# A vision tower on one core: the second shared block is multiplied ahead of the second expert stage

## The chip, the core and the metric

The kernel runs on one core of a Trainium2 chip. A core has five engines with queues of their own: TensorE (PE, matrix products), VectorE (DVE), ScalarE (ACT), GpSimd (POOL) and SyncE (SP, which here only issues DMAs). They run side by side and wait for one another through semaphores. The metric is the device time of one execution in microseconds (us); lower is better.

## The reference, cut to what matters

The program takes 32 images, cuts them into patches, embeds them (1184 tokens of 256 numbers) and sends them through two layers of attention and experts. The change touches the last step, the second layer's experts:

```python
logits = hidden @ router_w.T
top_vals, top_idx = jax.lax.top_k(logits, K)        # K = 1 of 16 experts
...
routed_in = hidden[None, :, :] * scores.T[:, :, None]
gate_up = jnp.einsum('nth,nhf->ntf', routed_in, gate_up_proj)
gate, up = jnp.split(gate_up, 2, axis=-1)
routed_out = jnp.einsum('ntf,nfh->nth', up * jax.nn.silu(gate), down_proj)
expert_sum = routed_out.sum(axis=0)
shared = jax.nn.silu(hidden @ shared_gate_w.T) * (hidden @ shared_up_w.T) @ shared_down_w.T
return (shared + expert_sum).reshape(b, s, h)
```

Each token goes to one of 16 experts, and every token also goes through a shared layer of width 1024. Both results are added to the token: h = h + shared + experts.

## The kernel before, in words

The tokens stand in ten tiles of 128 (the last has 32) in `h`, the normalised ones in `xn`, and turned ones in `xT`. The code of each engine is written out as one program per engine, so the order on each engine is the order of the source; nothing is scheduled by a planner.

The shared layer runs in three blocks of tokens, `BLOCKS`: 0 and 1 of 512 tokens, 2 of 160. `shared_block(bl)` on TensorE first makes the hidden layer, eight times a gate product and an up product into PSUM banks; ScalarE takes the gate (`silus`, line 1051), VectorE multiplies it with the up product (`shared_hidden`, line 1531) into `sT`. Then TensorE makes the output products, one token tile after the other, and VectorE adds each to `h` (`shared_out`, line 1539, which raises `sho_taken`). Every product is recorded under the helper's line 1570, every transposition under line 1581.

The routed experts run on tokens sorted by expert. GpSimd scatters the rows of `xn` into a DRAM buffer `sorted_x` (line 655). SP loads one tile of 128 sorted rows after the other (line 541); TensorE turns them, multiplies with the tile's expert and multiplies out, 25 tiles in a written-out software pipeline; VectorE copies each result (line 1470) and GpSimd stores it to `sorted_y` (line 666). When all 25 are stored, GpSimd gathers the rows back into token order, into `xn`, by ten indirect DMAs (line 677). VectorE waits for each and adds it to `h` (line 1557); `experts_done` counts these ten adds. SP waits for `experts_done` to reach ten, and then stores tile after tile of `h` to `out` (line 563), each when `sho_taken` says that its shared output is in it too:

```python
sp.wait_ge(experts_done, NT)
for t in range(NT):
    sp.wait_ge(sho_taken, t + 1)
    sp.dma_start(flat[P * t:P * t + m, :], h[0:m, t, :]).then_inc(stored, 16)
```

Before the change, block 0 stands ahead of the experts on all engines, and blocks 1 and 2 behind them. On VectorE the ten adds of gathered rows stand between the hidden products of block 1 and its output adds.

Of the kernel before, what the change touches and what calls it, by code (L numbers as in the profile page):

```python
# [56 lines left out]
def pipelined(engine, n, *stages):  # L57

    longest = max(delay for _, delay in stages)

    def step(at, r=None):

        for f, delay in stages:
            i = at - delay
            if r is not None:
                f(r * 2 + i, i % 2, r + i // 2)
            elif 0 <= i < n:
                f(i, i % 2, i // 2)  # L70

    first = (longest + 3) // 2
    for at in range(2 * first):
        step(at)
    with engine.Fori(first, n // 2) as r:
        step(0, r)
        step(1, r)
    for at in range(2 * (n // 2), n + longest):
        step(at)
# [12 lines left out]
def vit_tower(nc, a, out):  # L92
    ctx = ExitStack()
    with ctx:
# [205 lines left out]
        def bank(b, n=1):  # L300
            return psum[:, 512 * b:512 * (b + n)]
# [74 lines left out]
        def arrived(engine, name, n=None):  # L376
            engine.wait_ge(load_sem[name], 16 * (len(loads[name]) if n is None else n))
# [340 lines left out]
        def _(act):  # L718
# [148 lines left out]
            def scale_keys(v):  # L867
                which, cs, bl = QK[v]
                if which:
                    c0, n = BLOCKS[bl]  # L870
                    act.wait_ge(k_norm, sum(w for w, _, _ in QK[0:v + 1]))
                    seq = kn[:, cs[0]:cs[-1] + 1, :, c0 // B:(c0 + n) // B]
                    if len(cs) == 1:
                        seq = seq.rearrange("p c b n -> p (c b) n")
                    act.activation(seq, seq, ACT.Identity, scale=k_w[:, 0:1], bias=k_b[:, 0:1]).then_inc(khead_ready, 1)
# [169 lines left out]
            def silus(bl):  # L1045
                n = BLOCKS[bl][1]
                for v in range(bl * (SF // P), (bl + 1) * (SF // P)):
                    act.wait_ge(shg_mm, v + 1)
                    if v >= 2:
                        act.wait_ge(sT_ready, v - 1)  # L1050
                    act.activation(sg[:, v % 2, 0:n], bank(v % 2)[:, 0:n], ACT.Silu).then_inc(silu_ready, 1)  # L1051

            silus(0)

            def xfront1(i, s, k):
                act.wait_ge(rows_mm[1], i + 2)
                act.activation(rowsT[1][:, s], bank(0)[:, 0:KC * P].rearrange("p (k n) -> p k n", k=KC), ACT.Copy)\
                   .then_inc(rowsT_ready[1], 1)
# [10 lines left out]
                   .then_inc(hidT_ready[1], 1)  # L1069

            pipelined(act, NT1, (xfront1, 0), (xback1, 2), (xsilu1, 1))
            silus(1)
            silus(2)


# [1 line left out]
        def _(dve):  # L1077
# [388 lines left out]
            def take_y(l):  # L1466
                def body(i, s, k):
                    dve.wait_ge(y_mm[l], i + 2)
                    dve.wait_ge(y_stored[l][s], k * 16)
                    dve.tensor_copy(rows_out[l][:, s, :], bank(6)[:, 0:ED]).then_inc(y_ready[l], 1)  # L1470
                return body
# [51 lines left out]
            def shared_hidden(bl):  # L1523
                n = BLOCKS[bl][1]
                if bl:
                    dve.wait_ge(sho_mm, 4 * bl)
                for f in range(SF // P):
                    v = bl * (SF // P) + f
                    dve.wait_ge(silu_ready, v + 1)
                    dve.wait_ge(shu_mm, v + 1)  # L1530
                    dve.tensor_tensor(out=sT[:, f, 0:n], in0=bank(2 + v % 2)[:, 0:n], in1=sg[:, v % 2, 0:n],  # L1531
                                      op=ALU.mult).then_inc(sT_ready, 1)

            def shared_out(bl):
                c0, n = BLOCKS[bl]
                for t in range(c0 // P, (c0 + n + P - 1) // P):
                    m = min(P, TOK - t * P)
                    dve.wait_ge(sho_mm, t + 1)
                    dve.tensor_tensor(out=h[0:m, t, :], in0=h[0:m, t, :], in1=bank(4 + t % 4)[0:m, 0:ED], op=ALU.add)\
                       .then_inc(sho_taken, 1)  # L1540

            shared_hidden(0)
            shared_out(0)

            def take_hid1(i, s, k):
                dve.wait_ge(hidT_mm[1], i)
                dve.wait_ge(silu1, i + 1)
                dve.tensor_tensor(out=hid[1][:, s, FF1:2 * FF1], in0=bank(2 + s)[:, FF1:2 * FF1], in1=hid[1][:, s, 0:FF1],  # L1548
                                  op=ALU.mult).then_inc(hid_ready[1], 1)

            pipelined(dve, NT1, (take_hid1, 1), (take_y(1), 3))
            shared_hidden(1)
            dve.wait_ge(sho_taken, 4)
            for t in range(NT):
                m = P if t < NT - 1 else B
                dve.wait_ge(gathered[t], 2 * 16)
                dve.tensor_tensor(out=h[0:m, t, :], in0=h[0:m, t, :], in1=xn[0:m, t, :], op=ALU.add)\
                   .then_inc(experts_done, 1)
            dve.wait_ge(experts_done, NT)
            shared_out(1)  # L1560
            shared_hidden(2)
            shared_out(2)


# [1 line left out]
        def _(pe):  # L1566
            def product(dst, terms):

                for n, (l, r) in enumerate(terms):
                    last = pe.matmul(dst, l, r, start=n == 0, stop=n == len(terms) - 1)  # L1570
                return last
# [11 lines left out]
            def prep_step(n):  # L1583
# [11 lines left out]
                if what in ("v", "b1"):  # L1595
                    u = 5 if what == "v" else 4
                    pe.wait_ge(k_norm if QK[u][0] else q_norm, sum(w == QK[u][0] for w, _, _ in QK[0:u + 1]))
# [153 lines left out]
            def queries_keys(v0, v1):  # L1751
                for v in range(v0, v1):
                    which, cs, bl = QK[v]
                    c0, n = BLOCKS[bl]
                    pe.wait_ge(xT_ready, (c0 + n + P - 1) // P)
                    if v >= 6:
                        u = v - 6
                        pe.wait_ge(k_norm if QK[u][0] else q_norm, sum(w == QK[u][0] for w, _, _ in QK[0:u + 1]))
                    w = kT if which else qT
                    for i, c in enumerate(cs):  # L1760
                        last = product(bank(2 + v % 6)[:, n * i:n * i + n],
                                       [(w[:, k, P * c:P * c + P], xT[:, k, c0:c0 + n]) for k in range(KC)])
                    last.then_inc(qk_mm, 1)
# [288 lines left out]
            def shared_block(bl):  # L2052
                c0, n = BLOCKS[bl]
                for f in range(SF // P):
                    v = bl * (SF // P) + f
                    if v >= 2:
                        pe.wait_ge(silu_ready, v - 1)
                    product(bank(v % 2)[:, 0:n], [(gT[:, k, P * f:P * f + P], xT[:, k, c0:c0 + n]) for k in range(KC)])\
                        .then_inc(shg_mm, 1)
                    if v >= 2:  # L2060
                        pe.wait_ge(sT_ready, v - 1)
                    product(bank(2 + v % 2)[:, 0:n], [(upT[:, k, P * f:P * f + P], xT[:, k, c0:c0 + n])
                                                      for k in range(KC)]).then_inc(shu_mm, 1)
                pe.wait_ge(sT_ready, (bl + 1) * (SF // P))
                pe.wait_ge(slots_ready, 2)
                for t in range(c0 // P, (c0 + n + P - 1) // P):
                    m = min(P, TOK - t * P)
                    if t >= 4:
                        pe.wait_ge(sho_taken, t - 3)
                    product(bank(4 + t % 4)[0:m, 0:ED], [(sT[:, f, P * t - c0:P * t - c0 + m], dT[:, f, :])  # L2070
                                                         for f in range(SF // P)]).then_inc(sho_mm, 1)

            shared_block(0)
            pe.wait_ge(sho_taken, 4)
            arrived(pe, "gate_up")
            arrived(pe, "down")

# [20 lines left out]

            unrolled(NT1, (expert_of(1, "hidden"), 1), (expert_of(1, "out"), 3), (turn_rows(1), 0), (hidden1, 1), (turn_hidden1, 2), (out1, 3))
            pe.wait_ge(y_ready[1], NT1)  # L2100
            shared_block(1)
            shared_block(2)


# [16 lines left out]
```

## Time and profile before

| what | us |
|---|---|
| plain runs, median of 3 (lowest, highest) | 687.72 (687.22, 687.77) |
| the profiled execution | 692.83 |
| its span, first to last instruction | 691.2 |
| TensorE busy in the span | 602.4 (87%) |
| VectorE, ScalarE, GpSimd busy | 245.4, 253.0, 120.7 |

The profiled execution is 5.1 us longer than the median of the plain runs. Busy shares are means over a program of many stages; what the change touches lies behind 505 us of the span. Times of rows are us from the span's start. In rows, "out<-in" names what is written and what is read; most tiles of the kernel lie in one buffer, `arena`, and carry its name. A product of 32-bit numbers leaves two records in the trace, so x64 is 32 products.

### The profile page before, as it was taken

Reading aid. Unit: us, or ns where it says so; the run is one execution under the profiler, and the core shown is the slowest. Engines: PE = TensorE matmul, PEld = TensorE weight load, DVE = VectorE, ACT = ScalarE, POOL = GpSimd, SP = SyncE. Lnnn points to the kernel's source line nnn. Section 1 sums busy time; section 2 is a strip of 40 time slices with the busy share of each in tenths; the row PEclk is TensorE's granted clock in tenths of the full one; section 3 lists DMA queues with packets and bytes.
Section 4 is the critical chain, followed back from the end, with each engine's and each line's share of the span. In section 5 each row is a group of like instructions: output and inputs, shape, how many; then the busy total and the mean of one; then the engine's idle time right before and its main releaser. Section 6 shows DMA issues by size and latency. Waiting matters only on the chain.

```text
span 691.2 us, 11071 instructions
## 1 busy us (share of the span) xinstructions
PE 602.4 (87%) x3490; PEld 418.9 (61%) x3491; DVE 245.4 (35%) x649; ACT 253.0 (37%) x662; POOL 120.7 (17%) x205
## 2 busy tenths in 40 slices
PE   3798978999846999999984787878899999998998
PEld 2686447888634567777663545546744756664486
DVE  4467245566242122222222143765331022222231
ACT  0364773445211332223320367871541033331101
POOL 1100124331005000000006301320032011114200
PEclk9899987999755999999996698997599999999999
DMA  9869845322742101001005890000072022222110
GB/s 209 201 200 327 289 167 183 57 43 51 200 133 91 34 32 30 30 30 34 27 15 151 291 380 12 1 0 0 1 230 99 11 74 84 92 75 69 34 58 14
DMA packets 68826, 70.17 MB, mean 102 GB/s; under 512 B 25857, under 2 KB 58607, under 8 KB 68754
## 3 DMA queue, kind: packets, MB, share of 16 engines
q1 hardware_dynamic: 64072, 57.55, 27.5%
q0 software_dynamic: 3872, 10.36, 4.4%
q10 hardware_dynamic: 842, 1.71, 1.1%
q8 instruction: 26, 0.43, 0.3%
q14 instruction: 14, 0.11, 0.1%
HBM read 51.61 MB, written 17.99 MB: 101 GB/s over the span
## 4 chain that ended last, share of the span: by engine, by line
PE 71%; ACT 8%; issue 7%; DVE 7%; POOL 3%; DMA 3%; SPq 0%; POOLq 0%; ACTq 0%; DVEq 0%
PE psum L1570 49%; PE psum L1581 11%; PE psum L1797 3%; PE psum L1835 2%; DMA arena<-in_x 2%; PE psum L1812 2%; POOL arena L708 1%; POOL sorted_x L655 1%; PE psum L2010 1%; PE psum L1676 1%; ACT xT L810 1%; DVE xn L1200 1%; DVE stats L1205 1%; PE psum L1770 1%; ACT L733 1%
## 5 line engine op out<-in xcount | busy, mean ns | idle before, releaser
L1570 PE MATMUL psum<-arena 128*128 (+2 forms) x848 | 259.9, 455 | 13.2 <-DMA arena<-in_L_tok_b_proj 6.1
L1570 PEld LDWEIGHTS psum<-arena 128*128 128x128 f32 (+1 forms) x848 | 159.0, 196 | 80.7 <-issue 59.1
L1581 PE MATMUL psum<-ident,arena 128*128 128x128 f32 (+2 forms) x647 | 103.3, 294 | 37.2 <-issue 9.4
L1581 PEld LDWEIGHTS psum<-ident,arena 128*128 128x128 f32 (+2 forms) x647 | 80.1, 152 | 71.0 <-issue 38.4
L1570 PE MATMUL psum<-xT,arena 128*128 128x512 f32 (+1 forms) x240 | 82.7, 501 | 0.5 <-DVE arena L1470 0.5
L1570 PEld LDWEIGHTS psum<-xT,arena 128*128 128x128 f32 x240 | 42.0, 193 | 39.6 <-issue 38.4
L666 POOL DMA_DIRECT2D sorted_y<-arena x42 | 22.8, 544 | 231.8 <-DVE arena L1470 231.8
L1464 DVE COPY arena<-psum 128x512 f32<-128x512 f32 x34 | 23.5, 692 | 64.9 <-PE psum L1570 64.9
L976 ACT ACTIVATE arena<-psum,b1T 128x128 f32<-128x128 f32 x136 | 36.9, 382 | 19.4 <-PE psum L1581 19.4
L967 ACT ACTIVATE arena<-psum 128x256 f32<-128x256 f32 x17 | 6.5, 383 | 87.3 <-PE psum L1581 87.3
L1470 DVE COPY arena<-psum 128x256 f32<-128x256 f32 x42 | 17.6, 419 | 54.8 <-PE psum L1570 54.8
L1051 ACT ACTIVATE arena<-psum 128x512 f32<-128x512 f32 (+1 forms) x24 | 12.0, 500 | 68.4 <-PE psum L1570 68.4
L655 POOL DMA_INDIRECT sorted_x<-xn,slot x20 | 19.4, 971 | 97.8 <-DVEq L1445 92.3
L1581 PE MATMUL psum<-ident,xn 128*128 128x128 f32 x80 | 18.8, 367 | 16.3 <-DVE xn L1200 12.3
L1548 DVE TENSOR_TENSOR arena<-psum,arena 128x256 f32<-128x256 f32 x25 | 10.6, 425 | 57.7 <-ACT arena L1063 57.7
L1531 DVE TENSOR_TENSOR arena<-psum,arena 128x512 f32<-128x512 f32 (+1 forms) x24 | 13.7, 569 | 47.9 <-PE psum L1570 47.7
L632 POOL TENSOR_TENSOR arena<-arena,k_of 128x296 f32<-128x296 f32 x32 | 21.3, 686 | 36.2 <-PE psum L1812 35.2
L1581 PEld LDWEIGHTS psum<-ident,xn 128*128 128x128 f32 x80 | 12.7, 197 | 21.5 <-DVE xn L1200 10.3
L1676 PE MATMUL psum<-arena 128*128 128x256 f32 x108 | 24.4, 380 | 0.5 <-issue 0.5
L1068 ACT ACTIVATE arena<-psum 128x256 f32<-128x256 f32 x25 | 9.6, 383 | 39.8 <-PE psum L1581 39.8
L1676 PEld LDWEIGHTS psum<-arena 128*128 128x128 f32 x108 | 20.1, 190 | 3.4 <-issue 0.9
L810 ACT ACTIVATE xT<-psum 128x256 f32<-128x256 f32 x40 | 14.5, 383 | 20.2 <-PE psum L1581 19.8
(198 smaller groups left out, 698.9 us busy)
## 6 DMA issues: line engine op xcount, KB each, us to landing
arena<-in_L_ffn_w SPq DMA_DIRECT2D x16, 1024.0 KB, 9.2
arena<-in_L_ffn_gate_up_proj SPq DMA_DIRECT2D x16, 512.0 KB, 9.8
arena<-sorted_x SPq DMA_DIRECT2D x42, 128.0 KB, 2.0
sorted_y<-arena POOLq DMA_DIRECT2D x42, 128.0 KB, 2.0
sorted_x<-arena SPq DMA_DIRECT2D x5, 1024.0 KB, 8.8
arena<-in_L_ffn_down_proj SPq DMA_DIRECT2D x8, 512.0 KB, 8.5
arena<-in_x SPq DMA_DIRECT2D x12, 192.0 KB, 14.2
contexts<-arena SPq DMA_DIRECT2D x16, 128.0 KB, 1.7
```

The costliest lines, as they stand in the source:

```text
L632: pool.tensor_tensor(out=k_ring[i % 2][:, c], in0=kn[:, c, 2 * i:2 * i + 2, :].rearrange("p j (o n) -> p j o n", o=1) .broadcast_to((P, 2, ...
L655: pool.indirect_dma_start(out=sorted_x[l], out_offset=bass.IndirectOffsetOnAxis(ap=slot[0:n, l, t:t + 1].bitcast(U32), axis=0), in_=xn[0:n ...
L666: pool.dma_start(ys[:, bass.ds(i, 1), :], rows_out[l][:, s:s + 1, :]).then_inc(y_stored[l][s], 16)
L810: act.activation(xT[:, :, P * t:P * t + P], bank(t % (3 if n >= 2 else 2))[:, 0:KC * P].rearrange("p (k n) -> p k n", k=KC), ACT.Copy).the ...
L976: act.activation(hidT[0][:, s, c, :], bank(4, 2)[:, P * c:P * c + P], ACT.Gelu, bias=b1f[:, bass.ds(e * (FF0 // P) + c, 1)]).then_inc(hidT ...
L1464: dve.tensor_copy(hid[0][:, s, 512 * half:512 * half + 512], bank(2 + half)).then_inc(hid_ready[0], 1)
L1470: dve.tensor_copy(rows_out[l][:, s, :], bank(6)[:, 0:ED]).then_inc(y_ready[l], 1)
L1570: last = pe.matmul(dst, l, r, start=n == 0, stop=n == len(terms) - 1)
L1581: return pe.transpose(dst, src, ident[0:ident_n, 0:ident_n])
L1676: last = pe.matmul(bank(2 + t % G)[:, 0:ED], patchT[:, PC * t + f, :], wg_proj[:, f, :], start=f == 0, stop=f == PC - 1)
L1797: last = pe.matmul(bank(6)[64 * half:64 * half + S, P * j:P * j + P], image[:, k, 2 * i + j, 0:S], vT[:, k, P * half:P * half + P], start= ...
L1812: last = pe.matmul(bank(half)[64 * j:64 * j + 64, 4 * S * c:4 * S * c + 4 * S], qn_flat[r, at:at + QP], k_ring[i % 2][r, c, j, :, :], star ...
```

## The change

Block 1 moves ahead of the expert stage, on TensorE, ScalarE and VectorE; block 2 stays behind it. On VectorE the adds of gathered rows now follow the hidden products of block 2, and wait for all eight output adds of blocks 0 and 1. TensorE waits for the same eight before the experts.

```diff
@@ scalar @@
             silus(0)
+            silus(1)
...
             pipelined(act, NT1, (xfront1, 0), (xback1, 2), (xsilu1, 1))
-            silus(1)
             silus(2)
@@ vector @@
             shared_hidden(0)
             shared_out(0)
+            shared_hidden(1)
+            shared_out(1)
...
             pipelined(dve, NT1, (take_hid1, 1), (take_y(1), 3))
-            shared_hidden(1)
-            dve.wait_ge(sho_taken, 4)
+            shared_hidden(2)
+            dve.wait_ge(sho_taken, 8)
             for t in range(NT):
                 m = P if t < NT - 1 else B
                 dve.wait_ge(gathered[t], 2 * 16)
                 dve.tensor_tensor(out=h[0:m, t, :], in0=h[0:m, t, :], in1=xn[0:m, t, :], op=ALU.add)\
                    .then_inc(experts_done, 1)
             dve.wait_ge(experts_done, NT)
-            shared_out(1)
-            shared_hidden(2)
             shared_out(2)
@@ tensor @@
             shared_block(0)
-            pe.wait_ge(sho_taken, 4)
+            shared_block(1)
+            pe.wait_ge(sho_taken, 8)
             arrived(pe, "gate_up")
             arrived(pe, "down")
...
             pe.wait_ge(y_ready[1], NT1)
-            shared_block(1)
             shared_block(2)
```

TensorE before, from the last hidden products of block 0 to the first of the experts (`xT` is what the hidden layers read, `ident` marks a transposition, `tile_e` the number of a tile's expert):

```order
L1570 MATMUL psum<-xT,arena 128x512 [waits sT_ready]
L1570 MATMUL psum<-xT,arena 128x512
L1570 MATMUL psum<-arena 128x256 [waits slots_ready,sT_ready]
L1570 MATMUL psum<-arena 128x256 x31
L1581 MATMUL psum<-ident,arena 128x128 [waits rows_loaded10,ld_down,rowsT_ready1,ld_gate_up,sho_taken]
```

The same place on TensorE now, and its place behind block 1's hidden products:

```order
L1570 MATMUL psum<-arena 128x256 [waits slots_ready,sT_ready]
L1570 MATMUL psum<-arena 128x256 x31
L1570 MATMUL psum<-xT,arena 128x512 [waits silu_ready]
...
L1570 MATMUL psum<-arena 128x256 [waits sho_taken]
L1570 MATMUL psum<-arena 128x256 x7
L1581 MATMUL psum<-ident,arena 128x128 [waits rows_loaded10,ld_down,rowsT_ready1,ld_gate_up,sho_taken]
```

The first transposition of expert rows, with its waits for rows, weights and output adds, stands behind two blocks instead of one.

VectorE at the end of the program, the difference from the experts' last copies on (L1531 hidden products, L1557 and L1559 the adds of gathered rows before and now, L1539 the output adds):

```order
 L1470 COPY arena<-psum 128x256 x3
-L1531 TENSOR_TENSOR arena<-psum,arena 128x512 x8
-L1557 TENSOR_TENSOR h<-h,xn 128x256 x9
-L1557 TENSOR_TENSOR h<-h,xn 32x256
-L1539 TENSOR_TENSOR h<-h,psum 128x256 x4
 L1531 TENSOR_TENSOR arena<-psum,arena 128x160 x8
+L1559 TENSOR_TENSOR h<-h,xn 128x256 x9
+L1559 TENSOR_TENSOR h<-h,xn 32x256
 L1539 TENSOR_TENSOR h<-h,psum 128x256
 L1539 TENSOR_TENSOR h<-h,psum 32x256
```

Behind the experts VectorE keeps only block 2, with the ten adds of gathered rows between its hidden products and its two output adds. The orders of SP and GpSimd are the same in both kernels.

## Rows read from the trace of the kernel before

**Rows 1.** The page: the span, and the chain that ended last by engine.

```profile
span 691.2 us, 11071 instructions
...
PE 71%; ACT 8%; issue 7%; DVE 7%; POOL 3%; DMA 3%; SPq 0%; POOLq 0%; ACTq 0%; DVEq 0%
```

**Rows 2.** The chain in order of time, 507 to 691.2: start, length, what.

```profile
507.06 27.58 PE psum L1570 x64
...
534.73 0.70 DVE arena L1531
...
535.48 14.10 PE psum L1570 x64
...
549.60 0.43 DVE h L1539
...
550.07 0.45 PE psum L1581 x2
...
629.69 27.75 PE psum L1570 x64
...
658.28 22.79 PE psum L1570 x128
...
688.85 0.03 issue
```

**Rows 3.** Stretches: busy PE, PEld, DVE, ACT, POOL; granted clock, DMA share, GB/s.

```profile
620.00:630.00 10.00, 8.25 (x31) 4.78 (x30) 2.41 (x7) 1.77 (x6) 2.23 (x5) 1.00 0.15 52
630.00:640.00 10.00, 10.00 (x24) 4.37 (x23) 1.38 (x2) 1.79 (x3) 6.48 (x8) 1.00 0.27 79
...
680.00:691.20 11.20, 8.35 (x40) 5.44 (x38) 1.48 (x4) 0.30 (x1) 0.00 (x0) 1.00 0.05 15
```

**Rows 4.** GpSimd in order of time: start, length, operation, idle time before it.

```profile
629.93 0.54 POOL L666 DMA_DIRECT2D sorted_y<-arena  x1 [0.95 <-DVE arena L1470]
632.17 1.03 POOL L677 DMA_INDIRECT xn<-sorted_y,slot  x1 [1.70 <-DMA sorted_y<-arena]
...
642.27 0.95 POOL L677 DMA_INDIRECT xn<-sorted_y,slot  x1 [0.30 <-issue]
643.52 0.87 POOL L677 DMA_INDIRECT xn<-sorted_y,slot  x1 [0.30 <-issue]
```

**Rows 5.** Line 677, the ten gathers of the second layer.

```profile
L677 POOL DMA_INDIRECT xn<-sorted_y,slot x10: 872/946/1027, 632.2 to 643.5; - x10
...
DMA to landing us min/median/max: 2.3/2.8/2.8
```

**Rows 6.** Line 1557 and VectorE's timeline: the ten adds.

```profile
L1557 DVE TENSOR_TENSOR h<-h,xn x10: 404/418/420, 658.1 to 661.2; 128x256 f32<-128x256 f32 x9, 32x256 f32<-32x256 f32 x1
...
658.14 3.42 DVE L1557 TENSOR_TENSOR h<-h,xn 128x256 f32<-128x256 f32 x10
```

**Rows 7.** Line 563, stores of the output: the first five, the last three.

```profile
L563 SPq DMA_DIRECT2D out<-h x5: 349/440/454, 661.6 to 663.4; - x5
...
DMA to landing us min/median/max: 1.8/1.9/1.9
...
L563 SPq DMA_DIRECT2D out<-h x3: 330/333/333, 672.8 to 689.3; - x3
...
DMA to landing us min/median/max: 1.5/1.7/1.7
```

**Rows 8.** TensorE in order of time, block 1's output products, idle time before.

```profile
658.28 14.08 PE L1570 MATMUL psum<-arena 128*128 128x256 f32 x64 [0.85 <-DVE arena L1531]
```

**Rows 9.** Line 541, the first load of sorted rows in the second layer.

```profile
L541 SPq DMA_DIRECT2D arena<-sorted_x x1: 346/346/346, 525.0 to 525.0; - x1
...
DMA to landing us min/median/max: 2.0/2.0/2.0
```

**Rows 10.** Line 677, the ten gathers of the first layer.

```profile
L677 POOL DMA_INDIRECT xn<-sorted_y,slot x10: 876/946/1040, 369.5 to 380.8; - x10
...
DMA to landing us min/median/max: 2.4/2.8/5.6
```

## The prediction

> **What bounds the kernel now.** I read the page first: the span is 691.2 us, and the chain that ended last is 71% TensorE [rows 1]. Then I went to the stage that the diff touches, everything behind 500 us, and read the chain of waits there [rows 2]. The reader is to see TensorE work with only short breaks from 507.06 us to 688.85 us: shared block 0 (27.58 us of hidden layers, 14.10 us of output products), the expert tiles from 550.07 to 629.69, block 1, block 2. Its breaks are a DVE product of 0.70 us between the two halves of a block, 0.43 us in front of the experts, and the drain of the experts, where TensorE is busy 8.25 of 10 us [rows 2, 3]. The granted clock is 1.00, the 2.4 GHz level, in every one of these stretches [rows 3].
>
> Beside this chain stands a second one that begins when the last expert tile is stored. GpSimd issues that store at 629.93, gathers the rows back in ten indirect DMAs from 632.17 to 643.52, one every 1.25 us [rows 4], and each lands 2.8 us after its issue, the last (32 rows) after 2.3 [rows 5]. VectorE adds them to h in ten instructions, which here wait in its queue behind the products of block 1 and run only at 658.14, in 3.42 us [rows 6]. Then SP may store: five stores leave from 661.6 to 663.4, the others as their output tile comes free, the last at 689.3 [rows 7]. All of that has 42.67 us of block 1 (629.69 to 658.28 + 14.08 = 672.36) and 16.49 us of block 2 (to 688.85) over it [rows 2, 8]. So the second chain costs nothing today, and behind the last product only 688.85 to 691.2 = 2.35 us stand open: one add, one store.
>
> **What the change does, step by step.** No instruction of size is added or removed; 42.6 us of TensorE work move from behind the experts to ahead of them.
>
> On TensorE the same breaks stay. Block 0's output half is followed by block 1 without a wait, as block 1's by block 2 before (128 records in one piece from 658.28, [rows 2]); the break of 0.85 us inside block 1 [rows 8] moves with it; the 0.43 us wait for the adds now follows block 1; the drain of the experts is as long and is followed by block 2. Block 0 takes 507.06 to 549.57 = 42.51 us, block 1 42.67 [rows 2, 8]. I take 42.6 for the shift S; the two differ by 0.16, which is the whole of what I concede here. TensorE's last product then still ends near 688.8. Saving on TensorE: nothing.
>
> In front nothing is gained either: the first row tile of the experts is issued at 525.02 and lands 2.0 us later [rows 9], and TensorE wants it at 550.07 [rows 2]; 23 us of slack become 66.
>
> ScalarE and VectorE issue the same instructions; eight Silu and eight products with four adds come earlier. VectorE's order at the end matters: block 2's eight products, then the ten adds that wait for the gathers, then block 2's two output adds, which wait for all ten. What is queued behind the waiting add is therefore the last two output adds, and SP's ten stores wait for the same ten adds. SP's and GpSimd's own orders are unchanged; their waits end later.
>
> The second chain moves by S and keeps its length, while its cover shrinks from 59.2 to 16.5 us:
> - the last gather is issued at 643.52 + 42.6 = 686.12 and lands 2.3 later, at 688.42 [rows 4, 5]. The ninth lands at 642.27 + 42.6 + 2.8 = 687.67, and its add is over by then;
> - the tenth add takes 0.40 to 0.42 us [rows 6], with some 0.05 to start: done at 688.9. This is the moment at which TensorE ends anyway, so up to here the cover just holds;
> - now SP issues ten stores in a row instead of one. In the five that ran in a row the starts lie (663.4 − 661.6)/4 = 0.45 us apart, so the tenth starts 9 × 0.45 = 4.07 us after the first, at about 693.0 [rows 7]. The two output adds of block 2 are done by 689.8, before SP reaches their tiles;
> - from the start of the last store to the end of the span there are 691.2 − 689.3 = 1.9 us [rows 1, 7]. End: 694.9.
>
> Sum: 694.9 − 691.2 = **+3.7 us**, nearly all of it nine issues of SP that had stood under block 1 and block 2. The profiled execution, 692.83 us (691.2 and 1.63 around it), would become 696.5. The plain runs have a median of 687.72, 5.1 less than the profiled one; the stage in question runs at full clock in the profile, so I put the same 3.7 on the median: **691.4 us**.
>
> Bounds of the two uncertain terms. Ten stores in a row do not occur in this trace. From below: a store on its own occupies SP for 0.33 us [rows 7], and nine of these are 2.97, which gives +2.6. From above: a store on its own lands after 1.5 to 1.7 us, one of five in a row after 1.8 to 1.9, so up to 0.4 is lost to the others; with twice as many in a row I allow 1 us, which gives +4.7. I keep 0.45, the measured pitch of five. The gather's landing: below, 2.3 as now; above, 5.6, the longest in the first layer's gather, which ran beside weight loads [rows 10]; that would add 3.3. No load is open here, so I keep 2.3.
>
> The Trainium skill, DMA: Bandwidth & Descriptors, section "Issuing engines are not separate DMA queues", says that the sequencer's time to initiate a DMA is usually small relative to the DMA itself. With that page's fabric ceiling of 435 GB/s (Specifications) a store of 128 KB would take 0.30 us by estimate, and nine of them 2.7 us, for +2.3. Here the row speaks against it: one issue occupies SP for 0.44 us when five stand in a row [rows 7], so I go by issues.
>
> **Rivals.**
> 1. *The ten stores or the last gather run into a queue.* For it: the 5.6 us landing [rows 10]. Against it: the same ten gathers in this stage all land in 2.3 to 2.8 [rows 5]. Price 3.3 us on top: 694.7.
> 2. *Not slower: the expert stage waits in plain runs for something that loads late, and block 1 covers it.* Its place is the wait of TensorE's first transposition of expert rows for row tile, gate/up and down weights. Every microsecond that these come later than 550 us in the run without profile is won, up to S; it decides from 3.7 us on. For it: plain runs differ from the profiled one by 5.1 us, so not all is alike. Against it: rows land 23 us early here [rows 9]. With 4 us of such a wait 687.4, with 6 us 685.4.
> 3. *Covered after all.* The gathers run faster than in the profile, the ten adds are over some microseconds before TensorE's last product, and only a part of the stores stands behind it. It counts as no change from 691.4 − 689.1 = 2.3 us sooner on; at 2.5 us sooner the time is 688.9. Against it: both gathers of the trace run at the same pitch, ten in 11.3 us from the first start to the last [rows 5, 10], with and without loads beside them, so I see nothing that would speed them.
> 4. *The clock.* After the drain of the experts block 2 follows, with narrow products. If it fell to the 1.2 GHz level, 16.5 us would become about 33: near 704. Against it: block 1 after the same drain, and block 2 itself, ran at 1.00 [rows 3].
>
> **How the numbers follow.** Forecast (+2.6 to +4.9, the two terms' bounds with 0.2 for S above) 0.84; rival 1 0.05; rival 2 0.04; rival 3 0.05; rival 4 0.02. A difference of 0.2%, 1.4 us, is about what a measurement of this kernel can tell from no change. Slower by more than that (above 689.1): forecast, rivals 1 and 4, less a little of the forecast's low end, 0.89. Within it (686.3 to 689.1): rival 3, a part of rival 2 and that low end, 0.08. Faster: 0.03. The range takes the forecast's own 690.3 to 692.6 and reaches down to the upper edge of rival 3 and up into rival 1: 689.4 to 693.6.
>
> **What would show it.** In the profile of the changed kernel: expert rows start near 592.7 instead of 550.1; first and last gather issues near 674.8 and 686.1; the ten gathered adds no longer in one piece of 3.42 us but one every 1.25 us, the last ending near 688.9; ten stores in a row, 0.45 us apart, from about 688.9; TensorE's last product still near 688.8; the end of the chain made of DMA and SP, not of TensorE. Wrong would be: a first store well before 688 (cover kept), a pitch of stores near 0.33 or above 0.55, a landing of the last gather above 3 us, or an expert stage shorter than 79.6 us.

## The result and the profile after

Measured beside each other, the changed kernel takes 693.21 us (median of 17 runs, 688.44 to 697.17) and the kernel before 689.74 us (17 runs, 686.31 to 691.85). The ratio is 1.0053, with a 95% interval of 1.0029 to 1.0077: **slower by 3.7 us**, between 2.0 and 5.3. The three runs that stood ahead of the prediction were at the fast end of what the kernel before does, so both absolute times lie some 2 us above the forecast's 687.72 and 691.4, and the measured 693.21 is near the upper end of the range (693.6). The step between the two kernels is the one forecast.

Single runs of either kernel scatter by some microseconds, and much of that arises in front of the edit: in the eleven profiles of this study, whose code is the same up to block 0, the first product of block 0 starts anywhere from 497.55 to 506.91 us. So I count a **stage**, from that first product in TensorE's timeline to the end of the span, which is free of it. Before, the product starts at 506.91 and the stage is 691.2 − 506.91 = 184.3 us:

```profile
506.91 27.71 PE L1570 MATMUL psum<-xT,arena 128*128 128x512 f32 x64
```

(The expectations for the first four kernels counted from the chain's 507.06 [rows 2], 0.15 us less.)

TensorE's timeline of the changed kernel: start, length, line, operation, number of records, idle time before it and who ended it.

```profile
499.69 27.71 PE L1570 MATMUL psum<-xT,arena 128*128 128x512 f32 x64
528.26 14.08 PE L1570 MATMUL psum<-arena 128*128 128x256 f32 x64 [0.85 <-DVE arena L1531]
542.17 27.63 PE L1570 MATMUL psum<-xT,arena 128*128 128x512 f32 x64
570.66 14.08 PE L1570 MATMUL psum<-arena 128*128 128x256 f32 x64 [0.85 <-DVE arena L1531]
...
664.85 8.96 PE L1570 MATMUL psum<-xT,arena 128*128 128x160 f32 x64 [0.52 <-DVE arena L1470]
674.29 7.29 PE L1570 MATMUL psum<-arena 128*128 128x256 f32 x32 [0.49 <-DVE arena L1531]
```

Blocks 0 and 1 stand side by side with the same length and the same 0.85 us break that block 1 had behind the experts [rows 8]. TensorE ends at 681.58, which is 181.9 of the stage; before it was 688.85 − 506.91 = 181.9 as well. The span ends at 688.0, so the stage is 188.3: **+4.0 us, all of it behind TensorE's last product**. GpSimd and VectorE show what leads up to it, in the same form:

```profile
667.32 1.03 POOL L677 DMA_INDIRECT xn<-sorted_y,slot  x1 [1.70 <-DMA sorted_y<-arena]
...
674.93 1.14 POOL L677 DMA_INDIRECT xn<-sorted_y,slot  x1 [0.30 <-issue]
...
678.87 0.87 POOL L677 DMA_INDIRECT xn<-sorted_y,slot  x1 [0.30 <-issue]
```

```profile
674.16 1.75 DVE L1559 TENSOR_TENSOR h<-h,xn 128x256 f32<-128x256 f32 x5
676.45 0.43 DVE L1559 TENSOR_TENSOR h<-h,xn 128x256 f32<-128x256 f32 x1 [0.54 <-DMA xn<-sorted_y,slot]
...
681.23 0.41 DVE L1559 TENSOR_TENSOR h<-h,xn 32x256 f32<-32x256 f32 x1 [0.48 <-DMA xn<-sorted_y,slot]
```

The ten adds were one piece of 3.42 us before [rows 6]. Now five run in one piece behind block 2's hidden products, the other five wait each for its gather, and the last is done at 681.64, within 0.1 us of TensorE's last product. Then come the stores (line 563, all ten), and the last steps of the chain that ended last are no longer TensorE's. The view of that chain stops with VectorE's last instructions, at 682.4; the stores stand behind it.

```profile
L563 SPq DMA_DIRECT2D out<-h x10: 348/446/453, 681.7 to 686.0; - x10
...
DMA to landing us min/median/max: 1.6/1.9/1.9
```

```profile
678.87 2.33 DMA xn<-sorted_y,slot
681.20 0.02 issue
681.23 0.43 DVE h L1559
```

Where before five stores left early and the others one by one [rows 7], all ten leave in a row, (686.0 − 681.7)/9 = 0.48 us apart, and the span ends 2.0 us after the last has started.

At the end of the program (line 94) two more rows matter below. GpSimd's queue closes with a long instruction, DRAIN, and SP goes on past its wait for the stores with a branch. Here the drain ends at 670.5 + 16.0 = 686.5, 1.1 us ahead of SP's branch:

```profile
L94 POOLq DRAIN  x1: 16008/16008/16008, 670.5 to 670.5; - x1
...
L94 SPq COMPARE_BRANCH  x1: 38/38/38, 687.6 to 687.6; - x1
```

### The profile page after: what moved, and what is told of

Read it like the earlier page. It is cut to its first block, busy times and chain, and to the rows that moved or that the text cites. A ratio compares the mean times of both kernels' runs of the same rounds, so it can differ in the third digit from the quotient of the medians.

```text
span 688.0 us, 11071 instructions
## 1 busy us (share of the span) xinstructions
PE 597.4 (87%) x3490; PEld 414.1 (60%) x3491; DVE 247.7 (36%) x649; ACT 252.6 (37%) x662; POOL 121.1 (18%) x205
## 4 chain that ended last, share of the span: by engine, by line
PE 69%; issue 8%; ACT 7%; DVE 6%; POOL 4%; DMA 3%; SPq 0%; POOLq 0%; ACTq 0%; DVEq 0%
PE psum L1570 47%; PE psum L1581 11%; PE psum L1797 3%; PE psum L1835 2%; DMA arena<-in_x 2%; PE psum L1812 2%; POOL arena L708 1%; POOL sorted_x L655 1%; PE psum L2010 1%; POOL xn L677 1%; PE psum L1676 1%; ACT xT L810 1%; PE psum L1770 1%; DVE h L1185 1%; ACT L733 1%
## 5 line engine op out<-in xcount | busy, mean ns | idle before, releaser
L1581 PE MATMUL psum<-ident,arena 128*128 128x128 f32 (+2 forms) x647 | 100.8, 289 | 35.7 <-issue 9.7
L1581 PEld LDWEIGHTS psum<-ident,arena 128*128 128x128 f32 (+2 forms) x647 | 78.2, 149 | 69.3 <-issue 38.7
L1531 DVE TENSOR_TENSOR arena<-psum,arena 128x512 f32<-128x512 f32 (+1 forms) x24 | 13.7, 569 | 47.9 <-PE psum L1570 47.7
```

The lines of the kernel that those rows point to most:

```text
L1581: return pe.transpose(dst, src, ident[0:ident_n, 0:ident_n])
```

## The experiments

Each kernel is timed beside the kernel before on the same chip; the ratio is to that. The stage is read from each kernel's own profile, one per kernel. A step of 1 us is 0.15%, and the intervals of the ratios reach 0.3 to 0.4% to either side, so the timing alone doesn't show steps of that size; they are read from the stages. How far a stage repeats can be seen from TensorE's last product: in the nine kernels that leave TensorE's work as it was before or after the change, or move a part of block 1 back, it ends 181.9 to 182.1 us into the stage.

### Stores that follow the adds

```diff
-            sp.wait_ge(experts_done, NT)
             flat = out.rearrange("b n e -> (b n) e")
             for t in range(NT):
+                sp.wait_ge(experts_done, t + 1)
                 sp.wait_ge(sho_taken, t + 1)
```

> The changed kernel, with SP waiting for one gathered add per tile instead of for all ten. The stage is counted from the first product of block 0 to the end of the span: 184.1 us in the kernel before, 188.2 in the changed one. Theory (nine extra store issues in a row at the end are the loss): eight stores leave one every 1.25 us between the gathers, only tiles 8 and 9 are left behind the last add; the stage falls by 3.5 us to 184.7, the time to within 0.1% of the kernel before (ratio 1.000 to 1.002). Rival (the loss is the last gather itself and the adds behind it, the stores come for nothing once data are there): the stage stays above 187.5 and the ratio at 1.005. Rival 2 (stores beside gathers share the sixteen DMA engines): gathers land later than 2.3 to 3.5 us, and less than 2 us come back.

Measured: ratio 1.0049 (1.0017 to 1.0081). The first product of block 0 starts at 497.55 and the span ends at 684.8: stage 187.25, only 1.1 us below the changed kernel. The theory as stated failed. By these two numbers the first rival (187.5 or more, ratio 1.005) does nearly as well as the second, so the rows have to decide. They are line 677's gathers in this kernel, and the last instructions of SP and GpSimd:

```profile
L677 POOL DMA_INDIRECT xn<-sorted_y,slot x10: 923/949/1119, 665.3 to 676.9; - x10
...
DMA to landing us min/median/max: 2.7/3.1/3.9
...
L94 POOLq DRAIN  x1: 16060/16060/16060, 668.5 to 668.5; - x1
...
L94 SPq COMPARE_BRANCH  x1: 38/38/38, 683.0 to 683.0; - x1
```

Two things took the gain. Gathers beside stores land after 2.7 to 3.9 us in place of 2.3 to 3.5, so that the last add ends at 680.47, 182.9 of the stage and 1.0 later than in the changed kernel, as rival 2 expected; where on their way gathers and stores meet, no run shows. And the stores are through at 683.0, as SP's branch shows, yet the span goes on to 684.8. In the changed kernel it ends 0.4 us behind that branch; by that measure some 1.4 us are lost here to something else. What ends there is a drain in GpSimd's queue, 668.5 + 16.06 = 684.56. Its length says nothing, since it begins while gathers are still being issued; its end does. It ends 6.75 us behind the end of the last gather issue (676.89 + 0.92). The same holds before: 635.4 + 15.8 = 651.2, which is 6.8 behind 643.52 + 0.87 [rows 4], and nobody waited for it there:

```profile
L94 POOLq DRAIN  x1: 15805/15805/15805, 635.4 to 635.4; - x1
```

### 288 tokens behind the experts

```diff
+SHARED = [(0, 512), (512, 384), (896, TOK - 896)]
...
-            pe.wait_ge(sho_taken, 8)
+            pe.wait_ge(sho_taken, 7)
```

(The shared layer's loops take `SHARED` for `BLOCKS`, and VectorE's two waits are adapted.)

> The changed kernel with blocks of 512, 384 and 288 tokens: 896 tokens ahead of the experts, 288 behind, some 26 us of TensorE work as cover instead of 16.5. Theory (the gathers, adds and stores need about 21 us of cover, and all of them fit under 26): the stage returns to 184.1 to 184.6 us and the time to the kernel before (ratio 0.999 to 1.002), though three quarters of the work stay moved. Rival (the loss grows with the work moved ahead): 3/4 of the loss, stage 187.1, ratio 1.004.

Measured: ratio 0.9993 (0.9963 to 1.0023); from 500.93 to 685.2 the stage is 184.27, as before. Line numbers of this kernel are shifted by one:

```profile
655.70 15.79 PE L1571 MATMUL psum<-xT,arena 128*128 128x288 f32 x64 [0.52 <-DVE arena L1471]
672.11 10.74 PE L1571 MATMUL psum<-arena 128*128 128x256 f32 x48 [0.62 <-DVE arena L1532]
```

```profile
671.97 3.42 DVE L1560 TENSOR_TENSOR h<-h,xn 128x256 f32<-128x256 f32 x10
```

With 27 us of TensorE over the gathers the ten adds run in one piece again, 7.5 us ahead of TensorE's end. Moving three quarters of the work costs nothing: as long as the cover is longer than the chain, the loss does not grow with the work moved.

### Ten stores last, in the order of before

```diff
-                sp.wait_ge(sho_taken, t + 1)
+                sp.wait_ge(sho_taken, NT)
```

> The kernel before with its order unchanged, but SP holds all ten stores until the last shared output is added. This measures ten stores in a row by themselves: the gathers and adds stay under block 1. Theory: nine more issues at 0.45 to 0.48 us, stage 184.1 + 4.2 = 188.3, ratio 1.006. Rival (gathers and adds make the loss): stage 184.1, ratio 1.000.

Measured: ratio 1.008 (1.005 to 1.011); from 503.42 to 692.3 the stage is 188.9, +4.6.

```profile
L563 SPq DMA_DIRECT2D out<-h x10: 348/446/453, 686.0 to 690.3; - x10
...
DMA to landing us min/median/max: 1.6/1.9/1.9
```

The stores alone, with gathers, adds and GpSimd's drain long over, cost as much as the whole change and 0.6 us more: here they start when the last output add is done, 182.6 us into the stage, in the changed kernel at 182.0. That makes them sufficient; the stores that follow the adds and the two stores alone, below, show that they are not the only thing that holds the end.

### The same ten stores on two queues

```diff
@@ sync @@
+                if t % 2:
+                    continue
-                sp.wait_ge(sho_taken, t + 1)
+                sp.wait_ge(sho_taken, NT)
@@ scalar, at its end @@
+            act.wait_ge(experts_done, NT)
+            act.wait_ge(sho_taken, NT)
...
+            for t in range(1, NT, 2):
...
+                act.dma_start(flat[P * t:P * t + m, :], h[0:m, t, :]).then_inc(stored, 16)
```

> The kernel before with all ten stores held to the end, as in e3_before_ten_stores_last (stage 188.9), but every second one issued by ScalarE's queue. Theory (SP's issues, 0.44 to 0.48 us each in a row, set the pace): two queues issue side by side, the last store starts 2.1 us earlier, stage 186.8, ratio to the kernel before 1.004. Rival (the sixteen DMA engines or what feeds them set the pace, 128 KB in 0.45 us): issues on both queues stretch to about 0.9 us each, stage 188.5 or more, ratio 1.006 to 1.008.

Measured: ratio 1.0075 (1.0044 to 1.0105); from 501.79 to 689.9 the stage is 188.1, 0.8 below one queue. The stores of either queue:

```profile
L565 SPq DMA_DIRECT2D out<-h x5: 349/444/730, 684.3 to 686.3; - x5
...
DMA to landing us min/median/max: 1.8/2.5/3.0
```

```profile
L1081 ACTq DMA_DIRECT2D out<-h x5: 397/475/741, 684.3 to 686.3; - x5
...
DMA to landing us min/median/max: 2.1/2.7/3.1
```

All ten are issued within 2.0 us after the first, less than half of 4.3, and 2.3 us sooner than by SP alone, as the theory expected; yet most of that comes back as longer landings, nearer to the rival, and the stage lies between the two. On one queue every store lands 1.6 to 1.9 us after its issue, so nothing piles up behind the issues. On two queues the landings grow from 1.8 to 3.1 us and the issues to 0.74: there the transfers set the pace. The DMA rate, in 40 slices, for one queue (4.5 us from 686.8) and for two (4 us from 685):

```profile
GB/s 155 355 337 255 128 300 355 300 146 228 382 328 201 146 328 337 310 100 291 346 346 146 173 364 346 228 137 337 319 319 128 255 346 346 192 173 346 355 273 100
```

```profile
GB/s 0 51 266 348 348 318 359 359 338 318 318 328 369 338 359 328 338 349 297 317 399 379 318 338 328 318 328 358 358 338 349 348 297 297 236 317 297 297 134 51
```

One queue dips below 150 GB/s between stores and moves 264 GB/s in the mean of that window; two fill the dips, at some 340. By estimate from these rates, the 1.21 MB of the ten stores take 4.6 us at 264 GB/s and 3.6 at 340; of that 1.0 us, 0.8 shows in the stage. So the pitch of 0.48 us on one queue is not the fastest that the transfers can go. What sets it, SP's issuing or something else in that one queue, no run here separates.

### Only two stores

```diff
                 m = min(P, TOK - t * P)
+                if t < 8:
+                    continue
                 sp.wait_ge(sho_taken, t + 1)
...
-            sp.wait_ge(stored, 16 * NT)
+            sp.wait_ge(stored, 16 * 2)
```

> The changed kernel, with the stores of tiles 0 to 7 left out, so that only tiles 8 and 9 reach the output; it measures what the tail costs with two stores instead of ten and gathers undisturbed. With the kernel before at a stage of 184.3: if the nine issues are all of the loss, the last store starts at 182.8, the stage is 184.8 and the ratio 1.000 to 1.001. Rival (a second floor: GpSimd's closing drain ends 6.8 us behind the end of its last gather issue in every profile so far, and the program ends only after it): stage 187.0, ratio 1.004, although the stores are done by 184.6.

Measured: ratio 1.007 (1.0034 to 1.0107); from 503.57 to 690.8 the stage is 187.2, as the rival said.

```profile
L565 SPq DMA_DIRECT2D out<-h x2: 349/386/422, 686.2 to 686.6; - x2
...
L94 POOLq DRAIN  x1: 15992/15992/15992, 674.5 to 674.5; - x1
...
L94 SPq COMPARE_BRANCH  x1: 38/38/38, 688.2 to 688.2; - x1
```

SP has its two stores confirmed at 688.2; GpSimd's drain ends at 674.5 + 15.99 = 690.5, and the span at 690.8. Without eight of the ten stores 2.9 of the 4.0 us remain. The late gathers are thus paid for in two places: through the stores, which end the program in the changed kernel, and through this drain, which ends 1.1 us ahead of them there.

### Nothing behind the experts

```diff
             shared_block(0)
             shared_block(1)
-            pe.wait_ge(sho_taken, 8)
+            shared_block(2)
+            pe.wait_ge(sho_taken, NT)
...
-            shared_block(2)
```

(Likewise on ScalarE and VectorE.)

> The changed kernel with block 2 ahead of the experts as well, so that nothing of TensorE lies over the gathers. The stage is counted from the first product of block 0 to the end of the span (184.3 us before, 188.3 changed). Theory (the end is tied to the last expert tile, by gathers, adds and ten stores, and no longer to TensorE): the last expert tile comes 16.3 us later and everything behind it keeps its length, stage 204.6. Rival (TensorE still sets the end, within a few us): 188 to 192.

Measured in one run: 710.84 us, span 709.2; from 504.58 the stage is 204.6, to the tenth what the theory gives.

```profile
L677 POOL DMA_INDIRECT xn<-sorted_y,slot x10: 867/947/1027, 688.7 to 700.1; - x10
```

```profile
L563 SPq DMA_DIRECT2D out<-h x10: 349/445/452, 702.9 to 707.2; - x10
```

The first gather starts 184.1 us into the stage, 16.5 later than in the changed kernel, and the stage is 16.3 longer. Once the cover is used up, each further microsecond of it that is taken away is a microsecond of time.

### What GpSimd's closing drain hangs on

```diff
-                for t in range(NT):
+                for t in range(NT - 1 if l else 0, NT):
...
-                dve.wait_ge(gathered[t], 2 * 16)
+                if t == NT - 1:
+                    dve.wait_ge(gathered[t], 2 * 16)
```

> The changed kernel with nine of the ten closing gathers left out (only the 32 rows of tile 9 are gathered; the other nine adds take what stands in xn). Stage before 184.3 us, changed 188.3. Theory of the chain (gathers, adds, stores): with one gather the adds are done some 4 us before TensorE's last product, the stores follow the output adds, the stage is back at 184.3. On GpSimd's closing drain: if it is a fixed time behind the last gather issue, it ends 6.8 us after that issue's end, as in all profiles with ten; if it works off a backlog that the ten gathers leave, it ends much sooner, 1 to 3 us behind.

```diff
             gather(1)
+            pool.wait_ge(gathered[NT - 1], 2 * 16)
+            pool.memset(warm[:], 0.0)
```

> The changed kernel, in which GpSimd waits until its last gather has landed and then clears a small unused tile before its program ends. Stage changed 188.3 us. If the closing drain runs from the last gather (fixed, or a backlog), it ends 6.8 us behind the end of the last gather issue as before, at 186.8 of the stage, and the stage stays 188.3. If it runs from GpSimd's last instruction, it ends 6.8 us behind the clearing, near 188.4, and the stage grows to about 188.7.

Each of the two ran once (688.66 and 694.16 us, the kernel before 686.56). With one gather the stage is 687.0 − 502.75 = 184.25, as without the change. The adds run in one piece again and are over at 680.63, 4.0 us ahead of TensorE's last product, and the stores start before that product ends:

```profile
677.21 3.42 DVE L1560 TENSOR_TENSOR h<-h,xn 128x256 f32<-128x256 f32 x10
```

```profile
680.66 4.78 SPq L563 DMA_DIRECT2D out<-h  x10
```

So the chain of gathers, adds and stores is confirmed from another side. The drain of that kernel, and GpSimd's last instruction:

```profile
L94 POOLq DRAIN  x1: 7192/7192/7192, 670.2 to 670.2; - x1
...
670.38 0.92 POOL L677 DMA_INDIRECT xn<-sorted_y,slot  x1 [1.70 <-DMA sorted_y<-arena]
```

It ends 677.39 − 671.30 = 6.1 us behind, nearly as with ten, so a backlog of ten gathers is not what it works off. With the clearing behind the gathers:

```profile
L94 POOLq DRAIN  x1: 6892/6892/6892, 685.4 to 685.4; - x1
...
L94 SPq COMPARE_BRANCH  x1: 38/38/38, 691.8 to 691.8; - x1
...
685.40 0.10 POOL L716 MEMSET warm<- 128x1 f32 x1 [1.50 <-DMA xn<-sorted_y,slot]
```

It ends at 692.29, 6.8 us behind the clearing, and the stage grows to 692.5 − 503.71 = 188.8. (0.2 of the 0.5 us are not the drain's: the stores, too, are through 0.2 us later in the stage, 691.8 − 503.71 = 188.1 for 187.9.) In both kinds that were tried, a gather's issue and a clearing, the drain counts from GpSimd's last instruction. What it does in that time no run shows.

### Finer waits on TensorE, in the order of before

```diff
-                pe.wait_ge(sT_ready, (bl + 1) * (SF // P))
...
+                if bl:
+                    pe.wait_ge(y_ready[1], NT1)
...
+                    for f in range(SF // P):
+                        if t == c0 // P:
+                            pe.wait_ge(sT_ready, bl * (SF // P) + f + 1)
+                        last = pe.matmul(bank(4 + t % 4)[0:m, 0:ED], sT[:, f, P * t - c0:P * t - c0 + m], dT[:, f, :],
+                                         start=f == 0, stop=f == SF // P - 1)
...
-            pe.wait_ge(sho_taken, 4)
...
+                if i == 0:
+                    pe.wait_ge(sho_taken, 4)
...
-            pe.wait_ge(y_ready[1], NT1)
```

> The kernel before with TensorE's waits put where the data are first needed: each output product of a block's first tile waits for its own slice of the hidden layer instead of for the last slice; the wait for block 0's adds moves to the first transposition of expert hidden rows, the wait for the last expert copy to the output half of block 1. Theory (in this stage the end is set by TensorE and its breaks): breaks of 0.85, 0.85, 0.49, 0.43 and 0.5 us go, the stage shrinks by 2.6 to 3.1 us to 181.0 to 181.5, the ratio is 0.9955. Rival (the breaks come back one instruction later, as the last slice is late anyway or weight loads wait with the products): less than 1 us, ratio 0.999.

Measured: 682.68 us, ratio 0.9895 (0.986 to 0.9929), faster than both kernels. From 504.69 to 684.6 the stage is 179.9, 4.4 below before, where 2.6 to 3.1 were expected. TensorE's timeline:

```profile
504.69 27.71 PE L1570 MATMUL psum<-xT,arena 128*128 128x512 f32 x64
532.24 13.98 PE L2074 MATMUL psum<-arena 128*128 128x256 f32 x64
...
625.05 27.63 PE L1570 MATMUL psum<-xT,arena 128*128 128x512 f32 x64
652.52 13.98 PE L2074 MATMUL psum<-arena 128*128 128x256 f32 x64
666.33 8.86 PE L1570 MATMUL psum<-xT,arena 128*128 128x160 f32 x64
675.02 7.19 PE L2074 MATMUL psum<-arena 128*128 128x256 f32 x32
```

Every break between the halves of a block is gone. From the first hidden product of block 1 to its first output product it is 27.47 us, 28.59 before (629.69 to 658.28 [rows 2]): 1.12 us for a break that showed as 0.85. Read in the same way, block 0 gives 1.02 and block 2 0.65 us, and the stretch with the two waits around the experts 1.40: 4.2 us for breaks whose rows add up to 3.1. (Block 2 before:)

```profile
672.20 8.86 PE L1570 MATMUL psum<-xT,arena 128*128 128x160 f32 x64
681.54 7.29 PE L1570 MATMUL psum<-arena 128*128 128x256 f32 x32 [0.49 <-DVE arena L1531]
```

The expectation took a break for its idle time in the row, and that was too little. A part of the rest can be seen: without the break, the rows of the two halves overlap by 0.16 us (625.05 + 27.63 = 652.68, and the next starts at 652.52). The timed gain, 4.9 to 9.6 us by the interval, lies above the 4.4 of the stage; where the rest arises no run shows.

## Why the prediction was right

**The shift.** Forecast 42.6. The first gather starts 667.32 − 499.69 = 167.6 us after block 0, before 632.17 − 506.91 = 125.3: 42.4. No break of TensorE went or came.

**The cover.** The last add was to be done 688.9 − 506.91 = 182.0 us into the stage, just as TensorE ends; it is 681.64 − 499.69 = 181.95. One gather took 1.14 us to issue instead of 0.95, which used up what the smaller shift gave. That these two cancelled is luck, of 0.2 us. Landing of the last gather: 2.3 us, as forecast; rival 1's 5.6 did not come.

**The stores.** Forecast nine times 0.45 and then 1.9; measured nine times 0.48 and 2.0. These are the 0.3 us by which the profile's +4.0 exceeds +3.7; timed, it is 3.7 too.

**Rivals 2 to 4.** The first row tile of the experts was issued at 517.8 and landed some 2 us later, and TensorE wanted it at 585.25: 65 us of slack, and the expert stage, 585.25 to 664.85, took 79.6 us as before. The last add came no sooner. The granted clock was 1.00 from block 0 to 680 us, also in the stretch with the drain of the experts and the start of block 2 in it:

```profile
660.00:670.00 10.00, 8.25 (x50) 6.71 (x50) 2.90 (x8) 1.83 (x6) 3.68 (x6) 1.00 0.19 66
```

**Two steps went less far than they claimed, without harm to the sum.** The first is "so I go by issues". The pitch taken from five stores in a row was right for ten on one queue. But it is not a matter of issues alone: two queues, which issued all ten within half the time, gave back 0.8 of 4.6 us, and then the transfers set the pace. That bears out the sentence of the Trainium skill, DMA: Bandwidth & Descriptors, section "Issuing engines are not separate DMA queues", by which a second issuing engine saves only the time of initiating, though here that time was not small: 0.48 us apart, where 128 KB at 340 GB/s take 0.39 by estimate. The 435 GB/s that the Trainium skill gives on the same page, section Specifications, was too high a rate for these stores, which moved 264 GB/s on one queue and some 340 on two. The price from a row was better than the one from a rate.

The second is "nearly all of it nine issues of SP". I did not look at GpSimd's closing drain, because nothing waited for it in the profile before. That it stayed 1.1 us under the stores is luck: the sum had no term for it. With only two stores left, 2.9 of the 4.0 us stayed, and my expectation for the stores that follow the adds, 184.7 for 187.25, was wrong for this reason and for the later landings of gathers beside stores.

## What to carry to other kernels

Work of the bound engine that lies over a chain of transfers is cover, and moving it costs nothing until the cover is shorter than the chain; so lay the two chains on one time axis and see which ends last, to the end of the program and with every queue's closing instruction. Transfers that leave in a row cost their pitch, not their latency; measure it where the trace has a few in a row. A break on the bound engine between two dependent halves can go by waiting per slice; here the finer waits brought 4.4 us of the stage, and the move took 4.0.

## What the runs showed of the hardware

- The program ends only after a drain in GpSimd's queue, which ends 6.1 us (one gather) to 6.8 us (ten gathers, or a clearing of 0.10 us as its last instruction) behind GpSimd's last instruction. Where SP was past its last store 4.4 to 6.3 us behind that instruction (stores that follow the adds, two stores, the clearing), the drain set the end; in the changed kernel, with 7.9 us, it did not.
- Stores of 128 KB in a row from one queue start 0.48 us apart, at 264 GB/s with dips; the same stores from two queues ran at some 340, and landed up to 3.1 us after their issue for 1.9.
- Indirect gathers beside such stores landed after 2.7 to 3.9 us, without them in this stage after 2.2 to 3.5.
